# A graph layer on one core: early groups normalised between the node groups, x+h spread over the edge loop, four rows a partition

## The edit

Six early groups (0 to 5) get their statistics and their root beside node groups 5 and 7 to 11, and five of them are normalised there; the loop keeps this lead of five groups. They use a buffer of statistics of their own. TensorE's first sum no longer waits for GpSimd's signal behind the stored rows; VectorE waits for the store of the first sums instead. x+h is added in 49 chunks of at most 128 rows by 256, two at the start of each period from period 2 on and three in period 33, where it was done in 13 larger pieces in periods 1 and 2; the loop is split in two for that. Loads of x, stores of h and stores of the output give each partition four consecutive rows instead of four rows that lie 128 rows apart; the last transposes read every fourth column accordingly.

```diff
+LEAD = 6
+ADDING = 24
+EARLY_BESIDE = {5: 0, 7: 1, 8: 2, 9: 3, 10: 4, 11: 5}
...
+        early_stats = sb("early_stats", [P, 2, TILES, 6])
...
         def super_rows(t, s):
             n, rows = super_of(s)
-            return t[s * SUPER * P:s * SUPER * P + (n - 1) * P + rows, :].rearrange("(c p) n -> p c n", c=n)
+            return t[s * SUPER * P:s * SUPER * P + (n - 1) * P + rows, :].rearrange("(p c) n -> p c n", c=n)
...
             period(0, 0, GROUPS)
             period(1, 1, GROUPS)
-            period(2, 0, GROUPS)
-            with engine.Fori(0, (periods - 4) // 2) as i:
+            period(2, 0, GROUPS, True)
+            with engine.Fori(0, (ADDING - 2) // 2) as i:
+                period(2 * i + 3, 1, GROUPS, True)
+                period(2 * i + 4, 0, GROUPS, True)
+            with engine.Fori((ADDING - 2) // 2, (periods - 4) // 2) as i:
                 period(2 * i + 3, 1, GROUPS)
                 period(2 * i + 4, 0, GROUPS)
...
             pool.nop()
-            pool.sem_inc(ring_ones, 1)
...
-            pe.wait_ge(ring_ones, 2)
+            pe.wait_ge(ring_ones, 1)
             edge_loop(pe, group, product_and_last)
...
                 for c in range(n):
-                    m = (s * SUPER + c) * P
+                    m = s * SUPER * P + c
                     for h in range(HALVES):
                         last = pe.transpose(bank[2 * (s % 4) + c // 2][0:rows, c % 2 * D + h * P:c % 2 * D + (h + 1) * P],
-                                            y_t[:, h, m:m + rows], ident[:, :])
+                                            y_t[:, h, m:m + n * (rows - 1) + 1:n], ident[:, :])
...
                 if s:
                     normal(s - 1)
+                if s in EARLY_BESIDE:
+                    g = EARLY_BESIDE[s]
+                    early_root(g)
+                    if g:
+                        early_normal(g - 1)
             normal(supers)
...
-                if isinstance(g, int) and g + 1 < EARLY:
-                    early_normal(g + 1)
-                    if g + 2 < EARLY:
-                        early_root(g + 2)
+                if isinstance(g, int) and g + LEAD - 1 < EARLY:
+                    early_normal(g + LEAD - 1)
+                    if g + LEAD < EARLY:
+                        early_root(g + LEAD)
...
-            early_root(0)
-            early_root(1)
-            early_normal(0)
             edge_loop(act, group, part)
...
+                if s in EARLY_BESIDE:
+                    g = EARLY_BESIDE[s]
+                    early_statistics(g)
+                    if g:
+                        early_offset(g - 1)
             inverse(supers)
             offset(supers)
...
-            def add_residual(s):
-                n, rows = super_of(s)
-                dve.wait_ge(h_ready, s + 1)
-                to = xh[0:rows, super_chunks(s), :]
-                dve.tensor_tensor(to, to, h_sb[0:rows, super_chunks(s), :], ALU.add).then_inc(xh_steps, 1)
...
+            def add_residual(c):
+                rows = tail_rows if known(c, full) else P
+                to = xh[0:rows, bass.ds(c, 1), :]
+                dve.tensor_tensor(to, to, h_sb[0:rows, bass.ds(c, 1), :], ALU.add).then_inc(xh_steps, 1)
...
-                if isinstance(g, int) and g + 1 < EARLY:
-                    early_offset(g + 1)
-                    if g + 2 < EARLY:
-                        early_statistics(g + 2)
+                if isinstance(g, int) and g + LEAD - 1 < EARLY:
+                    early_offset(g + LEAD - 1)
+                    if g + LEAD < EARLY:
+                        early_statistics(g + LEAD)
...
-                if known(k, 1, 2):
-                    for s in residual_at[k][q]:
-                        add_residual(s)
+                if q == 0:
+                    if known(k, 2):
+                        dve.wait_ge(h_ready, supers + 1)
+                    if adds_residual:
+                        add_residual(k - 2)
+                        add_residual(k + (half - 2))
+                    if known(k, periods - 1):
+                        for c in (half - 1, full - 1, full):
+                            add_residual(c)
 
             stage(1, 1, per_period)
             stage(2, 0, per_period)
             dve.wait_ge(small_loaded, 64)
-            early_statistics(0)
-            early_statistics(1)
-            early_offset(0)
+            dve.wait_ge(gen_stored, 16)
             select(0, 0)
```

More of the change, by code:

```diff
@@ L265, in edge_loop, with period @@
         def edge_loop(engine, group, part):
-            def period(k, b, n):
+            def period(k, b, n, adds_residual=False):
                 for q in range(n):
-                    group(k, b, q)
+                    group(k, b, q, adds_residual)
                     if not known(k, 0):
@@ L363, in load_rows, with group @@
                              ).then_inc(sn_loaded[b], 16)
-            def group(k, b, q):
+            def group(k, b, q, adds_residual):
                 if q == 2:
@@ L512, in _ @@
                 pe.wait_ge(gen_kept, segs + 1)
+                pe.wait_ge(ring_ones, 2)
             pe.nop()
@@ L675, in take_edges, with early_root, early_normal @@
                                    ).then_inc(edges_copied, 1)
+            def early_root(g):
+                at = slice(g * TILES, (g + 1) * TILES)
+                act.wait_ge(early_var, g + 1)
+                act.activation(e_std[:, at], e_mv[:, at, 1], ACT.Sqrt, bias=eps[:, :]).then_inc(early_std, 1)
+            def early_normal(g):
+                act.wait_ge(early_scale, g + 1)
+                for t in range(g * TILES, (g + 1) * TILES):
+                    row = early(t)[:, 0:D]
+                    last = act.activation(row, row, ACT.Relu, bias=e_shift[:, t:t + 1], scale=e_rstd[:, t:t + 1])
+                last.then_inc(early_ready, 1)
             take_edges(0, edges_src)
@@ L800, in set_flag, with early_statistics, early_offset @@
                 dve.tensor_copy(flag[:, :], ok).then_inc(flag_ready, 1)
+            def early_statistics(g):
+                st = early_stats[:, g % 2]
+                dve.wait_ge(early_gathered[g], 16 * TILES)
+                for t in range(TILES):
+                    last = dve.bn_stats(st[:, t, :], early(g * TILES + t)[:, 0:D])
+                last.then_inc(early_steps, 1)
+                dve.wait_ge(early_steps, g + 1)
+                for t in range(TILES):
+                    last = dve.bn_aggr(e_mv[:, g * TILES + t, :], st[:, t, :])
+                last.then_inc(early_var, 1)
+            def early_offset(g):
+                at = slice(g * TILES, (g + 1) * TILES)
+                dve.wait_ge(early_std, g + 1)
+                dve.reciprocal(e_rstd[:, at], e_std[:, at]).then_inc(early_inv, 1)
+                dve.wait_ge(early_var, g + 1)
+                dve.wait_ge(early_inv, g + 1)
+                dve.scalar_tensor_tensor(out=e_shift[:, at], in0=e_mv[:, at, 0], scalar=-1.0, in1=e_rstd[:, at],
+                                         op0=ALU.mult, op1=ALU.mult).then_inc(early_scale, 1)
             def statistics(s):
@@ L854, in _ @@
                 dve.wait_ge(bases_set, 1)
-                for g in range(2 * RING):
-                    dve.wait_ge(early_gathered[g], 16 * TILES)
+                dve.wait_ge(early_ready, LEAD - 1)
                 dve.wait_ge(early_ones, 1)
@@ L1016, in group @@
+            half = full // 2
+            assert ADDING == half and full == 2 * half
+            def group(k, b, q, adds_residual):
                 g = k * GROUPS + q
-                if isinstance(g, int) and g + 1 < EARLY:
-                    early_offset(g + 1)
-                    if g + 2 < EARLY:
-                        early_statistics(g + 2)
+                if isinstance(g, int) and g + LEAD - 1 < EARLY:
+                    early_offset(g + LEAD - 1)
+                    if g + LEAD < EARLY:
+                        early_statistics(g + LEAD)
@@ L1069, in _ @@
             dve.tensor_tensor(bn_shift, beta_t[:, :], bn_shift, ALU.subtract).then_inc(bn_ready, 1)
-            dve.wait_ge(xh_steps, supers + 1)
+            dve.wait_ge(xh_steps, full + 1)
             for s in range(supers + 1):
```

## What the kernel has to compute

```python
h = jnp.maximum(_layernorm(x, axis=-1), 0.0)
z2 = jnp.concatenate([h[src], h[dst]], axis=1)
e = z2 @ W1 + b1
mean_agg = seg(e) / jnp.maximum(deg, 1.0)[:, None]
s = seg(jnp.abs(w)) + EPS
wn = w / s[dst]
dir_av = seg(e * jnp.abs(wn)[:, None])
dir_dx = jnp.abs(seg(e * wn[:, None]) - h)
out = jnp.concatenate([h, mean_agg, dir_av, dir_dx], axis=1) @ W2 + b2
out = out * snorm_n
out = relu((out - mean) / sqrt(var + BN_EPS) * gamma + beta)   # over the nodes
return x + (h + out)
```

## The kernel as it stood

| | before |
|---|---|
| median of 3 runs | 1155.98 us (1155.47 to 1159.93) |
| the profiled execution | 1154.97 us |
| its span in the trace | 1153.1 us |
| PE (TensorE matmul) busy | 807.0 us (70%) |
| POOL (GpSimd) busy | 805.6 us (70%) |
| DVE (VectorE) busy | 653.6 us (57%) |
| ACT (ScalarE) busy | 263.5 us (23%) |
| chain that ended last, by engine | POOL 41%, issue 28%, PE 10%, DMA 9%, DVE 6%, ACT 3% |

### Its profile

How to read it: one execution, slowest core, us unless ns; L and a number is a source line. 1 busy time by engine, 2 the same in 40 slices (tenths; PEclk the granted TensorE clock), 3 DMA queues, 4 the chain that set the end, 5 groups by cost and what they waited for, 6 DMA issues and landing times.

```text
span 1153.1 us, 17987 instructions
## 1 busy us (share of the span) xinstructions
PE 807.0 (70%) x4997; PEld 629.8 (55%) x4997; DVE 653.6 (57%) x1749; ACT 263.5 (23%) x530; POOL 805.6 (70%) x853
## 2 busy tenths in 40 slices
PE   2047787777666777778768777876777777777674
PEld 1025565566555555656556555655555556655464
DVE  6758755555555555555554555555555555555565
ACT  5744112111111111111111111111111111111106
POOL 5751777777777777777777777777777777777700
PEclk9998889888999988998998999899988988899997
DMA  9953445544445444444454555545554454544406
GB/s 290 357 179 91 131 145 144 143 141 144 142 143 143 143 140 134 134 134 142 143 140 137 143 143 142 141 143 143 142 140 143 143 143 144 142 138 129 131 10 223
DMA packets 117123, 170.81 MB, mean 148 GB/s; under 512 B 16779, under 2 KB 90477, under 8 KB 117101
## 3 DMA queue, kind: packets, MB, share of 16 engines
q0 software_dynamic: 39936, 109.11, 32.5%
q1 hardware_dynamic: 75227, 60.58, 18.0%
q10 hardware_dynamic: 1938, 0.85, 0.3%
HBM read 156.84 MB, written 13.64 MB: 148 GB/s over the span
## 4 chain that ended last, share of the span: by engine, by line
POOL 41%; issue 28%; PE 10%; DMA 9%; DVE 6%; ACT 3%; SPq 1%; DVEq 1%; POOLq 0%; ACTq 0%
POOL ring L456 41%; DMA ring<-h_rows,idx 8%; PE bank L533 4%; PE bank L551 2%; PE bank L558 1%; ACT y_t L750 1%; ACT y_t L665 1%; DMA h_rows<-y_t 1%; PE bank L544 1%; DVE stats L994 1%; DVE acc L923 1%; DMA xh<-in_x 1%; PE bank L545 0%; DVE stats L807 0%; DVE xh L988 0%
## 5 line engine op out<-in xcount | busy, mean ns | idle before, releaser
L456 POOL DMA_INDIRECT ring<-h_rows,idx x792 | 761.5, 962 | 269.4 <-issue 232.7
L533 PE MATMUL bank<-ring,sel 128*64 128x257 f32 x1608 | 238.9, 420 | 278.3 <-DMA ring<-h_rows,idx 246.8
L923 DVE TENSOR_TENSOR acc<-acc,bank 128x189 f32 x416 | 145.8, 351 | 309.2 <-PE bank L545 199.2
L533 PEld LDWEIGHTS bank<-ring,sel 128*64 128x64 f32 x1608 | 112.2, 143 | 353.7 <-issue 209.3
L713 ACT ACTIVATE grp<-bank 128x257 f32<-128x257 f32 x208 | 80.3, 386 | 783.3 <-PE bank L545 772.2
L558 PE MATMUL bank<-acc,w 128*128 128x182 f32 (+2 forms) x840 | 162.5, 342 | 1.4 <-ACT acc L736 1.4
L551 PE MATMUL bank<-acc,w 128*128 128x182 f32 (+2 forms) x840 | 156.4, 342 | 0.0
L551 PEld LDWEIGHTS bank<-acc,w 128*128 128x128 f32 x840 | 146.8, 215 | 0.0
L558 PEld LDWEIGHTS bank<-acc,w 128*128 128x128 f32 x840 | 144.8, 212 | 1.9 <-ACT acc L736 1.9
L544 PE MATMUL bank<-ident,grp 128*128 128x128 f32 x416 | 100.7, 328 | 17.0 <-DVE acc L923 16.8
L938 DVE TENSOR_TENSOR spread_b<-spread_b,bank 128x364 f32<-128x364 f32 (+2 forms) x105 | 55.3, 526 | 96.0 <-PE bank L551 88.4
(11 more groups left out here) (98 smaller groups left out, 542.9 us busy)
## 6 DMA issues: line engine op xcount, KB each, us to landing
acc<-first_sums SPq DMA_DIRECT2D x34, 819.0 KB, 5.7
ring<-h_rows,idx POOLq DMA_INDIRECT x792
xh<-in_x SPq DMA_DIRECT2D x12, 512.0 KB, 9.8
h_rows<-y_t SPq DMA_DIRECT2D x12, 512.0 KB
out<-xh SPq DMA_DIRECT2D x12, 512.0 KB
h_rows_sb<-h_rows SPq DMA_DIRECT2D x33, 182.0 KB
sn<-in_node_vec SPq DMA_DIRECT2D x33, 91.0 KB, 3.4
w<-in_L_gnn_W SPq DMA_DIRECT2D x1, 1024.0 KB, 6.6
```

The costliest lines, as they stand in the source:

```text
L456: pool.indirect_dma_start(out=ring[:, q % RING * TILES + t, 0:D], out_offset=None, in_=h_dram, in_offset=bass.IndirectOffsetOnAxis(ap=idx[ ...
L533: last = pe.matmul(group_ps[q % 2][u * COLS:(u + 1) * COLS, :], sel[:, q % 2, t, :], early(g * TILES + t) if was_early else ring[:, q % RI ...
L923: dve.tensor_tensor(to, to, turned[:, :, u, 0:SEL].rearrange("p h (v n) -> p v h n", v=SUMS), ALU.add).then_inc(added, 1)
```

## Measured

Change in run time: -1.2%.

The changed kernel takes 1143.45 us (median of 4 runs, 1142.0 to 1144.11) against 1156.88 us before (4 runs, 1155.47 to 1159.93): a ratio of 0.9882, 95% interval 0.9869 to 0.9895, 13.4 us less. The prediction said 1144 us.

A forecast was written before the change was run, and what follows sets the result against it. The prediction took GpSimd's 792 late gathers (962 ns each plus 0.30 us between) to set the pace, some 987 us untouched by the change. 1156 - 12 (start) - 1 (end) + 1 (GpSimd) = 1144 us, range 1133 to 1155.

The forecast's parts named there:

- The start: Before group 13's first gather: GpSimd's 22.5 us idle wait for group 10's sum shrinks, gather 12 us earlier.
- near 61: Start of the loop: TensorE's summing begins near 61 us instead of 67.
- about 36 us instead of 42: Ten groups before group 13's first gather: freed of six statistics and x+h, they take about 36 us, not 42.
- near 97: GpSimd's gather that was at 108.77 us goes out near 97, 12 us earlier.
- should end near 60: Node stage: six early groups' statistics and five normalisations move ScalarE's last own normalisation from 47.37–49.9 to end near 60.
- the stored rows are not later than now: Node stage: fewer, longer pieces offset the later end of the normalisations, so rows are stored no later.
- The allowance of 1 us: Loop: the 49 small additions fall where VectorE has slack; 1 us is added for GpSimd.
- The end: Behind the loop: longer pieces may save 1 us.
- The slower case: Last transposes, every fourth column read: doubled time loses about 9 us, tripled 23 us, giving 1167; slower had chance 0.09.

## Looking back

### Why the prediction was right

**The main cause.** GpSimd's gathers of stored rows set the pace from the first gather of group 13, the first that waits until a late group has been summed, to the last gather: 986.6 us before, 986.9 after. The change moved the start of that stretch from 108.77 to 98.08 us, 10.7 of the 10.8 us by which the profiled span fell. What moved it most is the wait that TensorE's first sum lost, for GpSimd's signal behind the stored rows: with that wait alone taken away the first sum went from 67.08 to 56.32, the gather from 108.77 to 98.22, and the kernel took 1146.37 us, 10.0 us less, beside the 13.4 us of the whole change. The parts overlap, so their worths do not add: the whole change without that part still took 1146.46 us, because the six early groups, normalised in the node stage, are alone worth 5.7 us where the wait stands.

**The start, term by term.** The prediction put the first sum "near 61" (62.64), the ten groups between it and that gather at "about 36 us instead of 42" (35.4 instead of 41.7), and the gather "near 97" (98.08). ScalarE's last own normalisation of the node stage "should end near 60": it ran from 59.88 to 62.43, 2.4 us later than said. The 36 us were right with a wrong count. The prediction freed the ten groups of six statistics; VectorE did six of them between the first sum and that gather before, and four after. So two went, with four large pieces of x+h.

**The sum.** It was 12 us less at the start, 1 us more for GpSimd and 1 us less at the end. The profiles show 10.7 less, 0.3 more and 0.4 less, 10.8 us together, and the medians fell by 13.4; where the other 2.6 us are, no trace shows. That 1144 lies within 0.6 us of the median is in part luck.

**The step that failed, without harm to the sum.** The prediction counted the early groups as one half of the gain, and said that the stored rows are not later than now. They are later: the load that SyncE issues behind them went out at 69.83 us instead of 67.00. With only the early groups put back behind the node stage it went out at 62.17, and the kernel took 1139.45 us, 4.0 us less than the changed kernel: once the wait is gone the early groups cost more than they bring. Their statistics and normalisations hold up the node stage, so the first sum started at 62.64 instead of 56.24. They shorten the ten groups only from 39.0 to 35.4 us. That is 6.4 us given for 3.5, and 2.9 us at the gather of group 13; the rest of the 4.0 us lies, in these two profiles, behind the last gather (28.3 us instead of 26.1 to the batch norm's aggregation), and nothing ties it to the early groups. About 1.9 us of the loss are an idle stretch of VectorE between its first and second selection matrix, 2.51 us in the changed kernel and 0.57 with the early groups put back. It took 2.1 to 2.6 us in all five kernels with early groups in the node stage and 0.6 to 1.2 in the three without; the profile names nothing that ended it, and its cause is open.

**x+h over the loop.** The prediction took x+h as time between the sums, and allowed 1 us for the 49 small additions. With the 13 large pieces put back into periods 1 and 2 the gather of group 13 went out 2.4 us later and the kernel took 1145.67 us, 2.2 us more. A larger part lies elsewhere: a gather that starts 0.05 to 0.1 us behind the start of a large piece takes 1.93 to 1.99 us instead of 0.95, and the 36 gathers from that of group 13 on took 49.0 to 51.0 us in the four kernels with large pieces and 45.3 to 46.3 in the four with chunks. From there to the last gather the four with chunks took longer, 938.3 to 941.6 us against 936.7 to 939.2. The ranges overlap; their means lie 2.4 us apart, and the gathers' own durations make up 2.3 of it. The allowance of 1 us was thus about half of that, and the saving in front of it had been left out.

That VectorE holds GpSimd up in this way is read from where the gathers end: in the four kernels with large pieces 18 gathers started 0.05 to 0.7 us behind the start of a piece, and all of them ended 0.81 to 0.82 us behind its end. It agrees with the Trainium skill, page "SBUF — State Buffer", section "SBUF: two separate sides": VectorE's operation with two SBUF inputs and a GpSimd operation that reads SBUF lock a shared pair of ports, and the one that starts first holds it for its whole length. The trace bears this out only where VectorE starts first: a piece that started 0.01 us behind a gather took 1.25 us instead of 1.22, so it was not held up for the gather's 0.94. The section "Who interferes with whom" of the same page of the Trainium skill infers that tensor_tensor leaves descriptor generation alone; here the gather as a whole is held up, and no run tells its reading of the indices from its writing of descriptors.

**The end.** Longer pieces were to save 1 us behind the loop; they saved 2.3 (31.3 to 29.0 us from the aggregation to the end), and with rows that lie 128 apart put back that stretch took 31.6 us. Against it stand 1.9 us in front of the aggregation that the prediction did not have: in this profile the last sum started 0.5 us later behind the last gather, and after 2.83 us without work it ran at the 1.2 GHz level (granted clock 0.50), which with the transposes behind it cost 1.3 us. With the rows, the early groups or the signal put back, that stretch took 26.1 to 26.3 us, against 26.4 before and 28.3 after, so these 1.9 us are not shown to belong to the change.

**The slower case.** The prediction feared strided reading in the last transposes, and named the Trainium skill's page "SBUF — State Buffer" for it. A group of eight took 1.23 us instead of 1.09, and 1.09 again with the rows put back, so there is a penalty, of 13%. That agrees in kind with the Trainium skill, which on that page, in the section on the DMA port swizzle, has each access that crosses into a new line of 16 bytes pay a penalty, and gives no size. Here the penalty stayed within the slack: TensorE still waited 0.18 us for ScalarE between such groups, and nothing was lost.

### What to carry to other kernels

Where one engine's stream sets the pace, look for what lets the first of its steady operations go, follow that chain back, and take the needless wait at its head away first: one semaphore alone did 10.0 us here, beside 13.4 for the whole change. Work that is brought forward to shorten such a chain must not stand in front of its head; here it was worth 5.7 us while the head waited anyway, and once it no longer did the kernel was 4.0 us faster without it, 2.9 of them in that chain. Parts of a change that fill the same gap have to be tried both alone and left out, since neither test by itself shows what each is worth in company.

### What the runs showed of the hardware that had not been expected

A VectorE addition with both inputs in SBUF, of 128 x 1024 float32, takes 1.22 us and lengthens a GpSimd indirect gather that starts 0.05 to 0.1 us behind its start from 0.95 to between 1.93 and 1.99 us. Gathers that started later in such an addition, up to 0.7 us, ended at the same point, 0.81 to 0.82 us behind its end. The other way round next to nothing is lost: a gather that started 0.01 us ahead took 0.94 us, and the addition 1.25. Timeline of the kernel before:

```profile
108.78 1.25 DVE L988 TENSOR_TENSOR xh<-xh,y_t 128x1024 f32<-128x1024 f32 x1
...
115.11 1.22 DVE L988 TENSOR_TENSOR xh<-xh,y_t 128x1024 f32<-128x1024 f32 x1
115.16 1.99 POOL L456 DMA_INDIRECT ring<-h_rows,idx  x1 [0.30 <-issue]
...
123.65 1.22 DVE L988 TENSOR_TENSOR xh<-xh,y_t 128x1024 f32<-128x1024 f32 x1
123.74 1.94 POOL L456 DMA_INDIRECT ring<-h_rows,idx  x1 [0.30 <-PE bank L533]
```

The gather that started ahead went out at 108.77. With chunks of 128 x 256 (0.42 us each) the longest of the 792 gathers took 1.30 us, where it took 1.99 before.
